# Attention layer, tail: sums before weighted values, layer-norm tiles shared by two engines, epsilon as a bias

## What was changed

Every layer norm of the main path hands `bn_aggr`'s variance straight to ScalarE, and epsilon, set once in `eps_sb` by GpSimd, is the bias of the logarithm. In the tail, `sums` of the last pair stands before `weigh`. The three layer norms of the tail divide the scaling: VectorE subtracts the mean from tiles 2 and 3 before it waits for the reciprocal root, ScalarE multiplies these by the root, and VectorE does both for tiles 0 and 1.

```diff
+            pool.memset(eps_sb[:], EPS).then_inc(eps_set, 1)
...
             def rstd_of(ready, k, v, ln, ln_done, dst, done):
-                act.wait_ge(ready, k + 1)
-                act.activation(ln[:], v[:], ACT.Ln).then_inc(ln_done, 1)
+                act.wait_ge(ready, (k + 1) * TT)
+                act.activation(ln[:], v[:, :, 1], ACT.Ln, bias=eps_sb[:, 0:1]).then_inc(ln_done, 1)
                 act.wait_ge(ln_done, k + 1)
                 act.activation(dst[:], ln[:], ACT.Exp, scale=-0.5).then_inc(done, 1)
...
             def prologue(c):
-                rstd_of(var_ready, 0, var, lnv, var_ln, rstd, rstd_ready)
-                rstd_of(var_ready, 1, var, lnv, var_ln, rstd, rstd_ready)
+                act.wait_ge(eps_set, 1)
+                rstd_of(var_ready, 0, mv, lnv, var_ln, rstd, rstd_ready)
+                rstd_of(var_ready, 1, mv, lnv, var_ln, rstd, rstd_ready)
...
+            def scale_half(k, dst):
+
+                act.wait_ge(tiles_centred, 2 * k + 2)
+                act.wait_ge(frstd_ready, (B - 1) * 3 + k + 1)
+                for t in (2, 3):
+                    act.activation(dst[:, t, :], dst[:, t, :], ACT.Copy, scale=frstd[:, t:t + 1]).then_inc(tiles_scaled, 1)
+
             def tail(c):
                 root_sum(c, PAIRS - 1)
-                for k in range(2):
-                    rstd_of(fvar_ready, (B - 1) * 3 + k, fvar, flnv, fvar_ln, frstd, frstd_ready)
+                for k, dst in enumerate((tmp, u_sb)):
+                    rstd_of(fvar_ready, (B - 1) * 3 + k, fmv, flnv, fvar_ln, frstd, frstd_ready)
+                    scale_half(k, dst)
...
-                rstd_of(fvar_ready, (B - 1) * 3 + 2, fvar, flnv, fvar_ln, frstd, frstd_ready)
+                rstd_of(fvar_ready, (B - 1) * 3 + 2, fmv, flnv, fvar_ln, frstd, frstd_ready)
+                scale_half(2, tmp)
...
             def tail(c):
 
+                pe.wait_ge(headed, c.pair(PAIRS - 1))
+                sums(c, PAIRS - 1)
                 weigh(c, PAIRS - 1)
-                sums(c, PAIRS - 1)
                 for v in (PAIRS - 2, PAIRS - 1):
                     pe.wait_ge(headed, c.pair(v) + 1)
...
-            def layer_stats(src, st, agg, v, ready, filled_tiles=None):
+            def layer_stats(src, st, agg, ready, filled_tiles=None):
...
                 settle(apart=True)
                 for t in range(TT):
-                    stepped(dve.bn_aggr(agg[:, t, :], st[:, t, :]))
-                settle()
-                dve.tensor_scalar(v[:], agg[:, :, 1], EPS, None, ALU.add).then_inc(ready, 1)
+                    dve.bn_aggr(agg[:, t, :], st[:, t, :]).then_inc(ready, 1)
...
+            def scale_halves(k, dst, src):
+
+                for t in (2, 3):
+                    dve.tensor_scalar(dst[:, t, :], src(t), fmv[:, t, 0:1], None, ALU.subtract).then_inc(tiles_centred, 1)
+                dve.wait_ge(frstd_ready, (B - 1) * 3 + k + 1)
+                for t in (0, 1):
+                    stepped(dve.tensor_scalar(dst[:, t, :], src(t), fmv[:, t, 0:1], frstd[:, t:t + 1],
+                                              ALU.subtract, ALU.mult))
+
             def tail(c):
...
-                layer_stats(y, fstats, fmv, fvar, fvar_ready, y_summed)
-                scale_y(B - 1, y)
+                layer_stats(y, fstats, fmv, fvar_ready, y_summed)
+                dve.wait_ge(fvar_ready, ((B - 1) * 3 + 1) * TT)
+                scale_halves(0, tmp, y)
+                dve.wait_ge(tiles_scaled, 2)
                 finish_x1(B - 1)
-                start_xd(B - 1)
+                dve.wait_ge(fvar_ready, ((B - 1) * 3 + 2) * TT)
+                scale_halves(1, u_sb, lambda t: x1[:, t, :])
+                dve.wait_ge(tiles_scaled, 4)
+                settle()
+                dve.wait_ge(out_stored, 16 * (B - 1))
+                quantise_scale(flat(u_sb), N)
...
-                layer_stats(f, fstats, fmv, fvar, fvar_ready, f_summed)
-                dve.wait_ge(frstd_ready, (B - 1) * 3 + 3)
+                layer_stats(f, fstats, fmv, fvar_ready, f_summed)
+                dve.wait_ge(fvar_ready, ((B - 1) * 3 + 3) * TT)
+                scale_halves(2, tmp, f)
+                settle()
                 for k in range(2):
-                    tiles, cols = slice(2 * k, 2 * k + 2), slice(256 * k, 256 * k + 256)
-                    for t in (2 * k, 2 * k + 1):
-                        last = dve.tensor_scalar(tmp[:, t, :], f(t), fmv[:, t, 0:1], frstd[:, t:t + 1],
-                                                 ALU.subtract, ALU.mult)
-                    stepped(last)
-                    settle()
+                    cols = slice(256 * k, 256 * k + 256)
+                    if k == 1:
+                        dve.wait_ge(tiles_scaled, 6)
                     dve.tensor_tensor(out_sb[:, cols], flat(tmp)[:, cols], flat(x1)[:, cols], ALU.add).then_inc(out_ready, 1)
```

More of the change, by code:

```diff
@@ L213, in wait_apart @@
         eng.sem_inc(carrier, 1)
-DVE_STEPS_PRO, DVE_STEPS_FIRST, DVE_STEPS_LOOP = 20, 28, 56
-DVE_STEPS_SCALED = 63
+DVE_STEPS_PRO, DVE_STEPS_FIRST, DVE_STEPS_LOOP = 12, 20, 36
+DVE_STEPS_SCALED = 45
 def layer(nc, ins, out):
@@ L244, in layer @@
         ones_sb = sb("ones", [128, 128])
+        eps_sb = sb("eps", [128, 1])
         ones = ones_sb[:, 0:DH]
@@ L260, in layer @@
         fstats, fmv = sb("fstats", [128, TT, 6]), sb("fmv", [128, TT, 2])
-        fvar, flnv, frstd = sb("fvar", [128, TT]), sb("flnv", [128, TT]), sb("frstd", [128, TT])
+        flnv, frstd = sb("flnv", [128, TT]), sb("frstd", [128, TT])
         xln, xn = sb("xln", [128, TT, DIM]), sb("xn", [128, TT, DIM])
@@ L268, in layer @@
         end_stats, end_mv = sb("end_stats", [ENDS, 6]), sb("end_mv", [ENDS, 2])
-        end_var, end_ln, end_rstd = (sb(n, [ENDS, 1]) for n in ("end_var", "end_ln", "end_rstd"))
+        end_ln, end_rstd = (sb(n, [ENDS, 1]) for n in ("end_ln", "end_rstd"))
         endsT = split("endsT", [128, ENDS])
@@ L335, in layer @@
         xd_turned, xd_copied, f_summed = sem("xd_turned"), sem("xd_copied"), sem("f_summed")
+        eps_set, tiles_centred, tiles_scaled = sem("eps_set"), sem("tiles_centred"), sem("tiles_scaled")
         wd_ready, null_ready = sem("wd_ready"), sem("null_ready")
@@ L338, in layer @@
         ends_in, ends_var, ends_logged, ends_rooted = sem("ends_in"), sem("ends_var"), sem("ends_logged"), sem("ends_rooted")
-        ends_stats, ends_mean = sem("ends_stats"), sem("ends_mean")
+        ends_stats = sem("ends_stats")
         ends_normed, ends_turned, ends_high, ends_low = sem("ends_normed"), sem("ends_turned"), sem("ends_high"), sem("ends_low")
@@ L706, in prologue @@
                 split_weights(1, w_q)
-                rstd_of(ends_var, 0, end_var, end_ln, ends_logged, end_rstd, ends_rooted)
+                act.wait_ge(ends_var, 1)
+                act.activation(end_ln[:], end_mv[:, 1:2], ACT.Ln, bias=eps_sb[0:ENDS, 0:1]).then_inc(ends_logged, 1)
+                act.wait_ge(ends_logged, 1)
+                act.activation(end_rstd[:], end_ln[:], ACT.Exp, scale=-0.5).then_inc(ends_rooted, 1)
                 squares(c, 5)
@@ L740, in body @@
                     if u in (2, 3, 7) and not c.first:
-                        rstd_of(fvar_ready, (c.b - 1) * 3 + (2, 3, 7).index(u), fvar, flnv, fvar_ln, frstd, frstd_ready)
+                        rstd_of(fvar_ready, (c.b - 1) * 3 + (2, 3, 7).index(u), fmv, flnv, fvar_ln, frstd, frstd_ready)
                     exps(c, u, 1)
@@ L750, in body @@
                     if u in (0, 1) and not c.last:
-                        rstd_of(var_ready, (c.b + 1) * 2 + u, var, lnv, var_ln, rstd, rstd_ready)
+                        rstd_of(var_ready, (c.b + 1) * 2 + u, mv, lnv, var_ln, rstd, rstd_ready)
+            def scale_half(k, dst):
[3 more added lines that the diff above has]
+                    act.activation(dst[:, t, :], dst[:, t, :], ACT.Copy, scale=frstd[:, t:t + 1]).then_inc(tiles_scaled, 1)
             def tail(c):
                 root_sum(c, PAIRS - 1)
-                for k in range(2):
-                    rstd_of(fvar_ready, (B - 1) * 3 + k, fvar, flnv, fvar_ln, frstd, frstd_ready)
+                for k, dst in enumerate((tmp, u_sb)):
+                    rstd_of(fvar_ready, (B - 1) * 3 + k, fmv, flnv, fvar_ln, frstd, frstd_ready)
+                    scale_half(k, dst)
                 for k in range(2):
                     act.wait_ge(xd_turned, k + 1)
-                    act.activation(xdT[:, 256 * k:256 * k + 256], ps_scores[:, k, 0:256], ACT.Copy) \
-                        .then_inc(xd_copied, 1)
-                rstd_of(fvar_ready, (B - 1) * 3 + 2, fvar, flnv, fvar_ln, frstd, frstd_ready)
+                    act.activation(xdT[:, 256 * k:256 * k + 256], ps_scores[:, k, 0:256], ACT.Copy).then_inc(xd_copied, 1)
+                rstd_of(fvar_ready, (B - 1) * 3 + 2, fmv, flnv, fvar_ln, frstd, frstd_ready)
+                scale_half(2, tmp)
             every_batch(act, prologue, body, tail)
@@ L1169, in prep_stats @@
```

(12 more changed lines are left out.)

## What the kernel has to compute

```python
# x: 8 batches x 512 tokens x 128; 16 heads of 64, 2 null keys per head
def layernorm(x, eps=1e-5):
    m = mean(x); v = var(x)
    return (x - m) / sqrt(v + eps)
def attn(x):
    xn = layernorm(x) * norm_g + norm_b
    q, k, v = xn @ Wq, split(x @ Wkv)          # + null keys and values
    sim = 8 * l2norm(q)*q_scale @ (l2norm(k)*k_scale).T + alibi, causal
    return softmax(sim) @ v @ Wout
def ffn(x):                                     # both sides quantised in blocks of 32 to a 6-bit grid
    return dequantised(x) @ dequantised(weight).T + bias
x = x + layernorm(attn(layernorm(x)))
x = x + layernorm(ffn(layernorm(x)))
```

## Where the time went without the edit

| what | value |
|---|---|
| median of 3 runs | 776.0 us (771.01 to 777.56) |
| profiled execution, its own time | 774.71 us |
| its span in the profile | 773.1 us |
| mean granted clock of TensorE | 0.981 |
| busy: PE, DVE, ACT, POOL | 93%, 69%, 60%, 58% |
| chain that ended last, by engine | PE 80%, DVE 9%, ACT 5%, issue 3%, POOL 2% |

### One profiled run, no edit

The page is one execution under the profiler, slowest core; times in us unless marked ns, Lnnn a source line. Parts: engine busy times, 40 slices in busy tenths (PEclk is TensorE's granted clock), DMA queues, the critical chain, the costliest instruction groups (busy, mean ns, idle before and its releaser), DMA issues.

```text
span 773.1 us, 20004 instructions
## 1 busy us (share of the span) xinstructions
PE 722.6 (93%) x6538; PEld 535.7 (69%) x6538; DVE 532.3 (69%) x1054; ACT 462.2 (60%) x805; POOL 450.9 (58%) x1173
## 2 busy tenths in 40 slices
PE   4699999999999999999999999999999999999883
PEld 3476767876777777876668767777777767787563
DVE  6746655688658875688666886488756886468537
ACT  4546766466646766577664767467665676647510
POOL 4136665467645675567654675466755676646840
PEclk9779999999999999999999999999999999999996
DMA  6500000000100001000010000000010000100010
GB/s 151 103 3 2 3 2 15 1 3 1 29 14 0 1 0 42 0 0 1 1 42 0 1 0 28 14 0 1 0 42 0 0 0 0 29 2 2 1 28 15
DMA packets 16239, 11.19 MB, mean 14 GB/s; under 512 B 1563, under 2 KB 15403, under 8 KB 16093
## 3 DMA queue, kind: packets, MB, share of 16 engines
q1 hardware_dynamic: 15534, 8.80, 4.5%
q0 software_dynamic: 640, 1.69, 1.0%
HBM read 8.32 MB, written 2.16 MB: 14 GB/s over the span
## 4 chain that ended last, share of the span: by engine, by line
PE 80%; DVE 9%; ACT 5%; issue 3%; POOL 2%; DMA 0%; DVEq 0%; SPq 0%; ACTq 0%; POOLq 0%
PE ps_scores L865 20%; PE ps_heads L884 16%; PE ps_work L913 10%; PE ps_work L928 7%; PE ps_work L811 6%; PE ps_work L813 5%; PE ps_work L812 5%; PE ps_work L896 5%; PE ps_work L894 2%; DVE qn L1241 1%; DVE q_lo L1259 1%; ACT k_hi L658 1%; PE ps_work L950 1%; POOL probs L524 1%; POOL added L538 1%
## 5 line engine op out<-in xcount | busy, mean ns | idle before, releaser
L524 POOL TENSOR_SCALAR_AFFINE_SELECT probs<-probs 128x128 f32<-128x128 f32 (+1 forms) x512 | 132.8, 297 | 248.3 <-ACT probs L620 240.4
L620 ACT ACTIVATE probs<-ps_scores 128x1024 f32<-128x1024 f32 (+2 forms) x192 | 170.2, 887 | 81.5 <-PE ps_scores L865 80.9
L548 POOL TENSOR_TENSOR added<-added,probs 128x258 f32<-128x258 f32 (+2 forms) x384 | 165.3, 437 | 20.3 <-issue 0.2
L884 PE MATMUL ps_heads<-probs,v_sb 128*64 128x512 f32 (+4 forms) x1280 | 156.9, 389 | 0.9 <-POOL probs L524 0.9
L884 PEld LDWEIGHTS ps_heads<-probs,v_sb 128*64 128x64 f32 x1280 | 82.0, 136 | 81.3 <-issue 69.9
L538 POOL TENSOR_TENSOR added<-probs 128x386 f32<-128x386 f32 x128 | 115.5, 924 | 0.0
L865 PE MATMUL ps_scores<-q_hi,k_hi 64*128 64x512 f32 (+4 forms) x640 | 104.8, 322 | 0.0
L643 ACT ACTIVATE r_s<-ps_work 128x512 f32<-128x512 f32 x64 | 38.3, 599 | 110.4 <-PE ps_work L896 110.3
L865 PE MATMUL ps_scores<-q_lo,k_hi 64*128 64x512 f32 (+4 forms) x640 | 94.4, 289 | 0.0
L865 PE MATMUL ps_scores<-q_hi,k_lo 64*128 64x512 f32 (+4 forms) x640 | 94.0, 288 | 0.0
L1224 DVE TENSOR_REDUCE ss<-sq 128x16 f32<-128x1024 f32 x64 | 77.8, 1216 | 22.2 <-ACT sq L632 21.7
(11 more groups left out here) (175 smaller groups left out, 1402.9 us busy)
## 6 DMA issues: line engine op xcount, KB each, us to landing
x_in<-in_L_attn_x_dram SPq DMA_DIRECT2D x8, 256.0 KB, 2.8
x<-in_L_attn_x_dram SPq DMA_DIRECT2D x8, 256.0 KB, 3.0
out_dram<-g_s SPq DMA_DIRECT2D x7, 256.0 KB, 2.4
heads<-in_L_attn_Wkv_dram SPq DMA_DIRECT2D x2, 512.0 KB, 5.6
k_rows<-in_krows_dram POOLq DMA_DIRECT2D x2, 493.9 KB, 12.3
heads<-in_L_attn_Wq_dram SPq DMA_DIRECT2D x1, 512.0 KB, 7.7
wout_sb<-in_L_attn_Wout_dram SPq DMA_DIRECT2D x1, 512.0 KB, 15.0
k_rows<-in_krows_dram POOLq DMA_DIRECT2D x2, 164.6 KB, 6.4
```

Source lines behind the costliest of these rows:

```text
L524: last = pool.affine_select(out=tk, in_=tk, compare_op=ALU.is_ge, fill=0.0, base=0, pattern=[[1, width]], channel_multiplier=-1)
L548: pool.tensor_tensor(a[:, at:], a[:, at:], p[:, PCOL[kt]:PCOL[kt] + QN[kt]], ALU.add) \
L620: act.activation(probs_sb[v % 2][:, :, p0:p0 + CW[j]], ps_scores[:, k % 4:k % 4 + 2, 0:CW[j]], ACT.Exp) \
L884: mm = pe.matmul(ps_heads[HALF[half], Q0[kt]:], v_sb[:, kt, h0:h0 + DH], probs[u % 2][half][:, PCOL[kt]:PCOL[kt] + QN[kt]], start=(kt == 0 ...
```

## Measured

Run time went down by 0.78%.

The changed kernel took 768.76 us (median of 20 runs, 765.2 to 771.13); the kernel before took 774.99 us beside it (20 runs, 770.86 to 777.56). The ratio is 0.9922, with a 95% interval of 0.9907 to 0.9937: 6.2 us less, of 4.9 to 7.2 us (774.99 x 0.0063 and x 0.0093). The profiled execution of the changed kernel took 765.44 us, its span is 763.8 us.

What follows compares the result with a forecast made beforehand. TensorE was taken to bound the kernel through the batches (93% busy), with gains only in tail and prologue: sums 1.0, layer norms 2.0 and prologue 1.1 us, 4.1 us in all, giving 771.9 us, range 767.5 to 775.5.

Steps and rivals of the forecast that it cites:

- The loop: In the batches: the epsilon steps leave VectorE where TensorE rarely waits for it; nothing counted for them.
- Sums ahead of the last weighted values: Tail, last pair: ScalarE's reciprocal runs beside the weighted values, so `heads` starts earlier; 1.0 us expected of 1.3 us.
- deduction of 0.3 us for four products of the pair before: Tail: four products of pair 6 still stand between and may end just after `heads`; hence 1.0 us instead of 1.3.
- Layer norms of the tail: Tail, three layer norms: each loses its epsilon step and half its scaling; 0.6 to 0.75 us each, 2.0 us together.
- Prologue: Prologue: the first epsilon step, 0.86 us on the chain, goes, and the second at about 0.2 us; 1.1 us gain.
- The slower rival: Seven batches: ScalarE's logarithm or changed step order delays exponentials half a microsecond and more each, giving 778 us; slower 0.04.

## Review

### Why the prediction was right, and where its sum was wrong

The forecast was 771.9 us, in a range of 767.5 to 775.5 us, and within 1%; the kernel took 768.76 us instead of 774.99 us, a gain of 6.2 us (4.9 to 7.2 us by the interval) where the sum said 4.1 us. The main cause of the gain is the tail, where TensorE has run out of work and every step is on the path: from the last 48 output products to the end it took 31.98 us instead of 35.17 us. The loop gave another 1.75 us, which the forecast had put at nothing. The range says little, since the 774.99 us of the kernel before lie in it too; what can be judged is the terms.

- Sums ahead of the last weighted values, forecast 1.0 us of a possible 1.3. Right in mechanism, and the whole came: ScalarE's reciprocal (two steps of 0.60 and 0.63 us) runs beside the weighted values, and with the old order alone put back the tail was 1.30 us longer. The deduction of 0.3 us for four products of the pair before, which stand between, was wrong; the output's statistics still start 1.5 us behind `heads`.
- Layer norms of the tail, forecast 2.0 us together, from an epsilon step less in each and a scaling that two engines share. Right in sum: 2.08 us, of which 0.17 us go back at the stores. Nearly all of it is the sharing. With VectorE scaling all four tiles again the tail was 1.75 us longer and the norms alone 1.94 us, which leaves 0.14 us for the three epsilon steps, or at most 0.38 us if an unexplained 0.08 us in each hand-over of that kernel is set apart. One such step took 0.17 us, and its hand-over went with it, but the logarithm with epsilon as its bias takes 0.28 us where it took 0.19 us without. The Trainium skill, "ScalarE: Activation LUTs", section "What ACT_TABLE_LOAD costs", says that each per-partition pointer operand adds about 93 ns to an activation; the trace agrees, with 0.283 against 0.188 us at the median.
- Prologue, forecast 1.1 us from two epsilon steps that go. This step failed. The epsilon step of 0.86 us was on the chain and went, and TensorE turned the normalised x 0.76 us earlier. But ScalarE's next step then waited 1.5 us for constants, which had landed at 12.38 us, and the first projection started at 13.29 us instead of 13.50 us. In the seven traces of kernels with the changed prologue it started between 13.19 and 13.75 us, and in six of them that step of ScalarE waited for the constants. I took a chain's step for its slack: the chain names what ended last, not how closely the next wait stands behind it.
- The loop, forecast nothing, since the epsilon steps leave VectorE "where TensorE rarely waits for it". This step failed as well: the stretch through the loop went from 530.14 to 528.39 us, and with the epsilon steps put back in the batches alone it was 530.10 us. About half is idle time of TensorE, and that is mostly ScalarE's queue. Once a batch, x lands late, ScalarE stands still at the logarithm of its variance (2.02 us in one batch), and exponentials and the high part of q wait behind it; VectorE's low part of q waits for that and TensorE for the low part, 0.41 us before and 0.23 us after in that batch. For the same landing of x the step costs TensorE about 0.19 us a batch if ScalarE reads it at this norm, whether it is put back there alone or at all five norms (0.11 us on average in the kernel before), and nothing that shows in these waits if it is executed and read by nobody, or put back at the other four norms alone. Over the five batches that is 0.6 of the 0.86 us by which the idle time fell; for the rest x landed earlier. TensorE's waits for the low part of q fell from 9.3 to 8.4 us in the stretch; I had read them as VectorE's affair and had not asked what that waited for. The other half isn't a wait: TensorE was busy for 518.75 us before and 517.86 us after with the same products, and for 518.5 to 518.8 us in every kernel that has the tile for variance plus epsilon again, whether the steps were read or not. What makes it so stays open.
- The slower rival, that ScalarE's logarithm released by another instruction would hold up the exponentials, named the right queue and the wrong sign: it is released earlier, and with the step put back, so that it waits longer, the exponentials and TensorE were late.

The sum came out as near as it did partly by luck: the prologue gave at most 0.2 of its 1.1 us and the loop 1.75 us instead of nothing, which pull against each other. The forecast also counted from 776.0 us, the median of three runs, where 20 runs gave 774.99 us. The gains located by marks are 3.2 us in the tail and 1.75 us in the loop, 4.9 us, the low end of the measured interval. The other 1.3 us of the median are not placed, the prologue's 0.2 us at most among them: in the first 200 us executions differ by more than the change could move. The first store came between 203.43 and 204.60 us in the three traces without the low clock near 40 us, and between 207.25 and 209.19 us in the five with it, the kernel before among these.

### What to carry to other kernels

A short step that feeds another engine is priced by what stands behind the waiting instruction in that engine's queue, not by the step: about 0.2 us ahead of one logarithm cost the busiest engine 0.1 to 0.2 us a batch, since the queue that waited held work for it, and the same step ahead of four other logarithms made it wait no longer. Before a step on the chain is booked as gain, look for the next wait that ends shortly behind it, a transfer above all; in this tail, with one engine working at a time for the most part, there was hardly any, and the terms came nearly as summed. Where runs spread by more than the terms, compare marks within the traces, and let each experiment predict its mark. And let an experiment put back one thing: a step that came back together with its tile left half of the loop's gain without a cause.

### What the runs showed that I had not expected

The granted clock near the start is a matter of the execution: from 40 to 50 us it was 0.57 to 0.65 in five traces and 1.00 in three, with kernels of the same prologue on both sides. Over the 20 runs of the changed kernel the time goes with the mean granted clock, 765.2 to 765.65 us at 0.989 and 0.990, and 770.02 to 771.13 us at 0.980: 5 us that no part of the change makes, against a gain of 6.2 us. A single pair of profiles would have told 9.3 us.

The loop is steadier than the whole. The five periods from store to store are 89.79 to 89.98 us before and 89.47 to 89.67 us after, so a third of a microsecond a batch shows there, where medians of 10 to 20 runs, with overlapping intervals, could not set apart two kernels that differ by 1.7 us in it.
